# Expert chunks of three batches moved behind the attention loop, chain pieces spread over more slots, and a new order inside a step

## The edit

The chunks of batches 0, 1 and 2 are all issued behind the attention loop, between the pieces of batch 3's chain. For every batch now ScalarE scales the first two chunks of a row tile and VectorE multiplies and adds the other two straight into the result; GpSimd adds only two tiles. Their banks are four, in turn, and the transposed inputs and routing weights of every batch are kept until then (in the weight ring and in the x tiles, free by that time). The chain's pieces lie two slots apart where many were one apart. In a step TensorE now does, behind the projections of q and k, the out-projection, the weighing, the scores and last v. At the start the scales of the first three weight groups come as four rows and are spread over the partitions by a matmul; the x tile of batch 1 is turned later; and from the ninth group on weights are made one step earlier and lowered on GpSimd at the start of a step.

```diff
 def prep_step(c):
-    return FIRST - 1 if c < 3 else max(c - 5, -1) if c < 32 else c if c < 44 else c + 4
+    return FIRST - 1 if c < 3 else max(c - 5, -1) if c < 8 else c - 6 if c < 32 else c if c < 44 else c + 4
...
-CHAIN_AT = [190, 260, 330, 393]
+CHAIN_AT = [190, 263, 336, 393]
-X1T, AMAX, SMOOTH, UNSMOOTH, SW, SX = 0, 2, 3, 5, 5, 6
+X1T, AMAX, SMOOTH, UNSMOOTH, SW, SX = 0, 2, 4, 6, 6, 8
...
-FFN_AT = [[CHAIN_AT[g] + 84 + 3 * f for f in range(FS)] for g in range(2)] + [
-    [CHAIN_AT[3] + t for t in (24, 27, 33, 34, 35, 46, 47, 60)], [CHAIN_AT[3] + GATE + 1] * FS]
+FFN_AT = [[CHAIN_AT[3] + t for t in ts] for ts in (
+    (-3, -2, -1, 1, 2, 3, 6, 10), (15, 16, 17, 21, 23, 28, 31, 35), (39, 41, 43, 45, 55, 57, 63, 70),
+    (GATE + 1,) * FS)]
+SCALE_AT = [[s + 3 for s in FFN_AT[g]] for g in range(3)] + [[CHAIN_AT[3] + SHARES + 1 + f for f in range(FS)]]
+ADD_AT = [[s + 2 for s in SCALE_AT[g]] for g in range(B)]
+MIX_AT = [[s + 4 for s in FFN_AT[g]] for g in range(3)]
...
         def f_bank(g, f):
-            return last_banks[f] if g == B - 1 else spare_banks[f % 4] if g == 2 else link_ps[:, :]
+            return last_banks[f] if g == B - 1 else spare_banks[f % CHUNKS]
...
+            def add_chunks(g, j):
+                pool.wait_ge(f_scaled, HALF * (TB * g + j + 1))
+                then(pool.tensor_tensor(acc[j][:, :], acc[j][:, :], part[j][:, :], ALU.add))
+                pool.tensor_tensor(acc[j][:, 0:D], acc[j][:, 0:D], acc[j][:, D:2 * D], ALU.add).then_inc(sum_made, 1)
...
+            def mix_chunk(g, f):
+                j, c = f // CHUNKS, f % CHUNKS
+                dve.wait_ge(f_made, FS * g + f + 1)
+                for e in range(2):
+                    ins = dve.scalar_tensor_tensor(x2[g][:, j, 0:D], f_bank(g, f)[:, e * D:(e + 1) * D],
+                                                   weight[g][:, j, 2 * c + e:2 * c + e + 1], x2[g][:, j, 0:D],
+                                                   ALU.mult, ALU.add)
...
             for n in range(FIRST, STEPS + 1):        # TensorE
...
                 tail(PER * n + 2)
-                if 0 <= n + 2 < STEPS:
-                    project_v((n + 2) // 2, n % 2)
-                tail(PER * n + 3)
                 if 0 <= n - 1:
                     project_out(n - 1)
+                tail(PER * n + 3)
+                if 0 <= n < STEPS:
+                    weigh(n)
                 tail(PER * n + 4)
                 if 0 <= n + 2 < STEPS:
                     scores(n + 2)
                 tail(PER * n + 5)
-                if 0 <= n < STEPS:
-                    weigh(n)
+                if 0 <= n + 2 < STEPS:
+                    project_v((n + 2) // 2, n % 2)
...
+            pe.wait_ge(blocks_in, 16 * STAGES)       # TensorE, before the loop
+            for c in range(STAGES):
+                pe.matmul(first_banks[c], blocks, block_rows[:, c, :], start=True, stop=True).then_inc(spread_first, 1)
```

More of the change, by code:

```diff
@@ L98 @@
[L98 to L100 removed]
+X1T, AMAX, SMOOTH, UNSMOOTH, SW, SX = 0, 2, 4, 6, 6, 8
+ROWS, ROWMAX, ROUND_AT, CLIP = 14, 16, 18, 20
+ROWS_W, ROWMAX_W, ROUND_W, CLIP_W = 20, 22, 24, 26
+QTURN, QT, QTURN_W, QT_W, SPREAD, SPREAD_READ = 26, 28, 30, 32, 34, 36
+MM1, DEQ1, TANH, ACTIVE, AMAX2, SMOOTH2, UNSMOOTH2, SDW, SA = 38, 40, 42, 44, 46, 48, 50, 50, 52
@@ L101 @@
+ROWS2, ROWMAX2, ROUND2, CLIP2 = 54, 56, 58, 60
+QTURN2, QT2, SPREAD2, SPREAD_READ2 = 62, 64, 66, 68
+MM2, DEQ2, ADD2, STATS2, RSTD2, NORM2 = 69, 71, 72, 74, 75, 77
+X2T, X2HI, X2LO, GATE, READ, ROUTE, PLACES, ROUTE_EXP, SHARES = 79, 81, 82, 84, 86, 88, 89, 90, 91
+GU_NEXT, DW_NEXT = 42, 52
 GU_FIRST, DW_FIRST = 120, 124
 XT_AT = {2: 168, 3: 183}
-END = CHAIN_AT[3] + 124
-FFN_AT = [[CHAIN_AT[g] + 84 + 3 * f for f in range(FS)] for g in range(2)] + [
-    [CHAIN_AT[3] + t for t in (24, 27, 33, 34, 35, 46, 47, 60)], [CHAIN_AT[3] + GATE + 1] * FS]
@@ L109 @@
-SCALE_AT = [[s + 2 for s in FFN_AT[g]] for g in range(3)] + [[CHAIN_AT[3] + 86 + 2 * f for f in range(FS)]]
-ADD_AT = [[s + 1 for s in SCALE_AT[g]] for g in range(B)]
-STATS3_AT = [CHAIN_AT[0] + 111, CHAIN_AT[1] + 111, CHAIN_AT[3] + 72, CHAIN_AT[3] + 111]
+END = CHAIN_AT[3] + 136
+HALF = CHUNKS // 2
+FFN_AT = [[CHAIN_AT[3] + t for t in ts] for ts in (
+    (-3, -2, -1, 1, 2, 3, 6, 10), (15, 16, 17, 21, 23, 28, 31, 35), (39, 41, 43, 45, 55, 57, 63, 70),
+    (GATE + 1,) * FS)]
+SCALE_AT = [[s + 3 for s in FFN_AT[g]] for g in range(3)] + [[CHAIN_AT[3] + SHARES + 1 + f for f in range(FS)]]
@@ L112 @@
+ADD_AT = [[s + 2 for s in SCALE_AT[g]] for g in range(B)]
+ADD_AT[2][1] = CHAIN_AT[3] + SDW + 1
+MIX_AT = [[s + 4 for s in FFN_AT[g]] for g in range(3)]
+MIX_AT[2][3] = CHAIN_AT[3] + UNSMOOTH2 + 1
+STATS3_AT = [CHAIN_AT[3] + t for t in (24, 48, 78, 108)]
 RSTD3, NORM3, STORE = 1, 4, 5
-IDX_TURN, MIX_TURN, ATOMS_MM, SAME_MM = 15, 20, 24, 33
+IDX_TURN, MIX_TURN, ATOMS_MM, SAME_MM = 15, 20, 24, 34
 ZERO_AT, FFN_IN = 12, 24
@@ L118 @@
 RAW_AT = 144
-WALL_AT = 151
+WALL_AT = 157
 def program(nc, a, out):
@@ L178, in program @@
         gap, share = sb("gap", [P, TB]), sb("share", [P, TB, 2])
-        weight, second = sb("weight", [P, TB, EXPERTS]), sb("second", [P, TB, EXPERTS])
+        weight = [sb(f"weight{g}", [P, TB, EXPERTS]) for g in range(B)]
+        second = sb("second", [P, TB, EXPERTS])
         slab_words = 2 * KT * (WIDE + D + EXPERTS) + 4096 + 2 * TB * EXPERTS
@@ L223, in program @@
         x2 = [tenant(0, f"x2_{k}", [P, TB, D + EXPERTS]) for k in range(2)]
-        x2t_hi, x2t_lo = tenant(0, "x2t_hi", [P, KT, S], F32R), tenant(0, "x2t_lo", [P, KT, S], F32R)
+        x2t_hi, x2t_lo = [tenant(0, "x2t_hi0", [P, KT, S], F32R)], [tenant(0, "x2t_lo0", [P, KT, S], F32R)]
         assert places[0] <= nc.sbuf_base
+        for tiles, name, k in ((x2t_hi, "x2t_hi1", 0), (x2t_lo, "x2t_lo1", 1)):
+            tiles.append(nc.alloc_sbuf_tensor_at(name, [P, KT, S], F32R, offset=xb_at + 4 * k * TB * D))
+        for g, slot in ((2, (LOADS - RING) % RING), (3, (LOADS - RING + 1) % RING)):
+            at = ring_at + slot * 4 * 4 * KT * 256
+            x2t_hi.append(nc.alloc_sbuf_tensor_at(f"x2t_hi{g}", [P, KT, S], F32R, offset=at))
+            x2t_lo.append(nc.alloc_sbuf_tensor_at(f"x2t_lo{g}", [P, KT, S], F32R, offset=at + 4 * KT * S))
+            x2.append(nc.alloc_sbuf_tensor_at(f"x2_{g}", [P, TB, D + EXPERTS], F32, offset=at + 8 * KT * S))
         w_rows = nc.alloc_sbuf_tensor_at("w_rows", [P, TB, D], F32, offset=upper_at)
@@ L306, in program @@
             sem(n) for n in ("gate_product", "gate_read", "gap_made", "gap_exp", "weights_made"))
-        f_made, f_scaled, f_taken, added, sum_made = (
-            sem(n) for n in ("f_made", "f_scaled", "f_taken", "added", "sum_made"))
+        f_made, f_scaled, f_mixed, f_taken, sum_made = (
+            sem(n) for n in ("f_made", "f_scaled", "f_mixed", "f_taken", "sum_made"))
         result_made, stored = sem("result_made"), [sem(f"stored{k}") for k in range(2)]
@@ L334, in load_group @@
                 rows = scales[g].rearrange("(k b) f -> b k f", k=KT)[:, :, pair * 256:(pair + 1) * 256]
+            if c < STAGES:
+                eng.dma_start(block_rows[:, k, :].rearrange("b (k f) -> b k f", k=2), rows).then_inc(blocks_in, 16)
             eng.dma_start(code[k][:, :].rearrange("p (k f) -> p k f", k=2), src).then_inc(w_in[k], 16)
-            for b in range(4):
+            for b in range(4) if c >= STAGES else []:
                 eng.dma_start(scal[k][b * BLK:(b + 1) * BLK, :].rearrange("p (k f) -> p k f", k=2),
@@ L408, in _ @@
                             sp.wait_ge(result_made, g + 1 + (j if g == B - 1 else 0))
-                            sp.dma_start(out[g, j * P:(j + 1) * P, :], x2[g % 2][:, j, 0:D])\
+                            sp.dma_start(out[g, j * P:(j + 1) * P, :], x2[g][:, j, 0:D])\
                               .then_inc(stored[g % 2], 16)
@@ L426, in _ @@
                                base=0, pattern=[[-1, P]], channel_multiplier=1).then_inc(consts, 1)
+            pool.memset(blocks, 1.0).then_inc(blocks_made, 1)
+            pool.wait_ge(blocks_made, 1)
+            pool.affine_select(out=blocks, in_=blocks, compare_op=ALU.is_ge, fill=0.0, base=0,
+                               pattern=[[1, P]], channel_multiplier=-BLK).then_inc(blocks_made, 1)
+            pool.wait_ge(blocks_made, 2)
+            pool.affine_select(out=blocks, in_=blocks, compare_op=ALU.is_ge, fill=0.0, base=BLK - 1,
+                               pattern=[[-1, P]], channel_multiplier=BLK).then_inc(blocks_made, 1)
             pool.dma_start(imp_sb, a["L0_ffn_importance"]).then_inc(imp_in, 16)
@@ L581, in tail @@
                     for f in range(FS):
-                        if s == ADD_AT[g][f]:
-                            add_chunk(g, f)
+                        if f % CHUNKS == HALF - 1 and s == ADD_AT[g][f]:
+                            add_chunks(g, f // CHUNKS)
                     t = s - STATS3_AT[g]
@@ L592, in _ @@
             for n in range(FIRST, STEPS + 1):
```

(112 more changed lines are left out.)

115 lines of the change are left out of this document (42 added, 73 removed).

## What the kernel has to compute

```python
# x: [4, 256, 256]; 16 heads of 128; all float32
def attn(x):                              # weights are codes times a scale per block of 32 rows
    q, k, v = (x @ (codes * repeat(scales, 32, 0)) + b  for each of q, k, v)     # [4, 256, 2048]
    p = softmax(q @ k^T / sqrt(128))      # per head, 256 x 256
    return (p @ v) @ wo + bo
def xattn(x, guw, dw):                    # per batch: SmoothQuant linear, SiLU gate, SmoothQuant linear
    ...
def ffn(x):
    top_w, top_idx = top_k(clip(x @ gate_w.T, -50, 50), 2)
    rw = softmax(top_w)
    # 8 experts; a scattered correction to W per expert, weighted by rw
    out = x @ W.T + contrib
x = layernorm(x + attn(x))
x = layernorm(x + xattn(x, ...))
x = layernorm(x + ffn(x))
```

## The kernel as it stood

| what | before |
|---|---|
| median of 3 runs | 533.23 us |
| the profiled execution's own time, its span | 528.22 us, 526.5 us |
| TensorE busy over the span | 430.8 us (82%) |
| VectorE, ScalarE, GpSimd busy | 329.3, 302.4, 266.1 us |
| mean granted TensorE clock | 0.942 |
| first projection of q begins | 16.40 us |
| TensorE busy, 460 to 474 us and 474 to 487 us | 7.98 of 14, 8.76 of 13 us |
| TensorE busy, 487 to 500 us and 500 to 513 us | 8.65 of 13, 7.78 of 13 us |

### Profiler output for the unedited kernel

How to read it: one execution, slowest core, us unless ns; L and a number is a source line. 1 busy time by engine, 2 the same in 40 slices (tenths; PEclk the granted TensorE clock), 3 DMA queues, 4 the chain that set the end, 5 groups by cost and what they waited for, 6 DMA issues and landing times.

```text
span 526.5 us, 9125 instructions
## 1 busy us (share of the span) xinstructions
PE 430.8 (82%) x3121; PEld 402.9 (77%) x3121; DVE 329.3 (63%) x762; ACT 302.4 (57%) x784; POOL 266.1 (51%) x341
## 2 busy tenths in 40 slices
PE   1679998889899979979979889897987886356665
PEld 1569997789898979969979878787987775255454
DVE  1366759777677657758778674587676537443335
ACT  2265444666676689658676655675664655344321
POOL 3173314787877667645445414483551545314324
PEclk9999889999999989989999999998998999968768
DMA  7538993443546651025433300124241000000000
GB/s 177 120 74 211 160 214 101 82 96 90 114 96 136 180 164 20 2 70 79 111 87 88 81 1 1 40 72 102 79 81 42 0 2 20 2 1 0 1 20 20
DMA packets 42093, 39.96 MB, mean 76 GB/s; under 512 B 7344, under 2 KB 40568, under 8 KB 41592
## 3 DMA queue, kind: packets, MB, share of 16 engines
q1 hardware_dynamic: 38736, 37.12, 30.1%
q0 software_dynamic: 2624, 1.72, 2.0%
q10 hardware_dynamic: 688, 0.55, 0.4%
HBM read 36.15 MB, written 3.22 MB: 75 GB/s over the span
## 4 chain that ended last, share of the span: by engine, by line
PE 48%; DVE 14%; POOL 13%; ACT 11%; issue 8%; DMA 4%; SPq 1%; ACTq 0%; POOLq 0%; DVEq 0%
PE qk_ps L621 3%; PE ptp L680 3%; POOL w_lo L454 3%; PE qk_ps L623 3%; PE qk_ps L622 3%; POOL prob L467 3%; ACT prob L1027 3%; PE out_ps L621 2%; PE link L621 2%; PE score L621 2%; PE out_ps L622 2%; PE score L623 2%; PE score L622 2%; PE out_ps L623 2%; PE o_ps L621 2%
## 5 line engine op out<-in xcount | busy, mean ns | idle before, releaser
L467 POOL TENSOR_SCALAR prob<-prob,rinv 128x256 f32<-128x256 f32 x128 | 78.9, 638 | 131.5 <-DVE rinv L1267 131.2
L454 POOL TENSOR_TENSOR w_lo<-code,w_hi 128x512 fp32r<-128x512 f32 x55 | 77.9, 1416 | 53.4 <-ACT w_hi L1006 53.1
L621 PE MATMUL qk_ps<-xt_hi,w_hi 128*128 128x256 f32 x256 | 80.7, 315 | 20.3 <-DVE qk_lo L1273 8.8
L1273 DVE SCALAR_TENSOR_TENSOR qk_lo<-qk_ps,bias,qk_hi 128x256 fp32r<-128x256 f32 x128 | 55.9, 478 | 50.5 <-ACT qk_hi L1037 50.2
L623 PE MATMUL qk_ps<-xt_hi,w_lo 128*128 128x256 f32 x256 | 74.5, 291 | 0.0
L622 PE MATMUL qk_ps<-xt_lo,w_hi 128*128 128x256 f32 x256 | 74.4, 291 | 0.0
L1045 ACT ACTIVATE o_hi<-o_ps,bias 128x256 fp32r<-128x256 f32 x64 | 30.6, 479 | 72.2 <-PE o_ps L623 72.2
L1037 ACT ACTIVATE qk_hi<-qk_ps,bias 128x256 fp32r<-128x256 f32 x128 | 54.1, 479 | 26.5 <-PE qk_ps L623 26.3
L621 PEld LDWEIGHTS qk_ps<-xt_hi,w_hi 128*128 128x128 f32 x256 | 50.7, 198 | 23.5 <-DVE qk_lo L1273 10.1
L1027 ACT ACTIVATE prob<-score,negmax 128x256 f32<-128x256 f32 x128 | 60.1, 481 | 6.3 <-DVE negmax L1285 6.3
L1285 DVE TENSOR_REDUCE negmax<-score 128x2 f32<-128x512 f32 x64 | 43.8, 685 | 22.0 <-PE score L623 21.7
(11 more groups left out here) (290 smaller groups left out, 1322.5 us busy)
## 6 DMA issues: line engine op xcount, KB each, us to landing
code<-in_L_attn_wq_codes SPq DMA_DIRECT2D x14, 256.0 KB, 2.5
scal<-in_L_attn_wq_scales SPq DMA_DIRECT2D x56, 64.0 KB, 3.6
code<-in_L_attn_wv_codes SPq DMA_DIRECT2D x14, 256.0 KB, 2.5
scal<-in_L_attn_wv_scales SPq DMA_DIRECT2D x56, 64.0 KB, 3.3
code<-in_L_attn_wo_codes SPq DMA_DIRECT2D x14, 256.0 KB, 2.7
scal<-in_L_attn_wo_scales SPq DMA_DIRECT2D x56, 64.0 KB, 2.4
code<-in_L_attn_wk_codes SPq DMA_DIRECT2D x13, 256.0 KB, 2.6
scal<-in_L_attn_wk_scales SPq DMA_DIRECT2D x52, 64.0 KB, 3.8
```

Source lines behind the costliest of these rows:

```text
L454: pool.tensor_tensor(weights(c, w_lo_sb), code[c % STAGES][:, :], weights(c, w_hi_sb).bitcast(F32), ALU.subtract).then_inc(w_lo["pool"], 1)
L467: pool.tensor_scalar(prob[n % 2][:, q, :], prob[n % 2][:, q, :], rinv[n % 2][:, q:q + 1], 1.0, ALU.mult, ALU.mult).then_inc(prob_made, 1)
L621: pe.matmul(dst, lh, rh, start=start, stop=False)
L1273: dve.scalar_tensor_tensor(qk_lo[n % 2][:, m, :], qk_ps[:, m, :], bias[:, at:at + 1], qk_hi[n % 2][:, m, :].bitcast(F32), ALU.add, ALU.sub ...
```

## Timing with the edit

The kernel now needs 9.9% less time.

| | before | after |
|---|---|---|
| median | 533.62 us (529.86 to 535.82, 4 runs) | 484.63 us (478.26 to 486.91, 4 runs) |
| ratio after to before, 95% interval | | 0.901 [0.890, 0.912] |
| span of the profiled execution | 526.5 us | 484.9 us |
| TensorE busy over the span | 430.8 us (82%) | 429.6 us (89%) |
| granted clock | 0.942 | 0.955 |

The kernel is 49 us faster; 26 us had been forecast. By them the gain is 53 us. TensorE does the same work (430.8 and 429.6 us), so what went is waiting.

A forecast was written before the change was run, and what follows sets the result against it. The prediction took TensorE, with the waits of its in-order list, to set the loop's pace. It summed 533 - 29 (loop) - 3 (start) - 5 (order, spacing) + 11 (behind the loop) = 507 us, likely between 491 and 524.

The forecast's parts named there:

- The loop's chunk steps: Attention loop: taking sixteen chunks out saves 26 us of matmuls and some 6 us of bank waits, counted as 29 us.
- The start: Before the first projection, which began at 16.4 us: fewer scale loads and batch 1's x turned later save 3 us.
- The wrong step: Outside the move: 3 us for the start, 5 us for new order and chain spacing, no term for weight making.
- The 5 us for order and spacing: In the loop: more work between weighing and out-projection, and chain pieces two slots apart, wait less: 5 us.
- Behind the loop: forecast 11 us more: After the loop: returning chunks mostly meet idle time, but overruns delay the chain and batch 2's chain ends later: 11 us charged.
- The reason: Behind the loop: 26 us of matmuls at full clock meet about 22 us of TensorE idle time in short chain gaps.
- about 22 had been counted: TensorE's idle time between the loop's end and batch 3's routing, about 22 us, to take the moved matmuls.
- The eight chunks at the end: At the kernel's end: a busier TensorE should be granted more clock, which shortens these chunks too; no separate size.
- The way to a slower kernel that I had named: Behind the loop: half clock stays, sixteen chunks land whole on batch 3's chain (52 us); about 550 us; slower chance 0.05.

## Looking back

### Why the direction was right and the size was wrong

**The main cause, by experiment.** The expert product comes in chunks of six matmuls of 512 columns. Sixteen chunks left a loop in which TensorE had no room and went to a stretch in which it waited. With those chunks alone put back in the loop of the changed kernel, in one bank, it took 506.7 us in place of 484.6: 22 us more by the medians, 27 by the means of the runs nearest the fastest. With order, spacing and weight making set back and only the move and the start kept, it took 487.3 us, against 533.6 before. In the loop the chunks cost 34.5 us, more than their own work: 96 matmuls at the 0.235 us between two of them at full clock are 22.6 us, and TensorE waited another 13.9 us for the bank to be read. Behind the loop, five of every six of their matmuls cost 4.5 us by the trace of the changed kernel and by the means, 8.2 us by the medians, and next to nothing (83.48 against 83.44 and 84.46 us) beside two kernels that differ from it in the loop only.

The two ways to measure the move don't agree: about 47 us together with the start and with three chains started later, where the rest is old, and 22 to 27 us alone, where the rest is new. In the traces steps 31 to 63 differ by 43.4 us in the first case and by 34.5 in the second. (A step is one head of one batch in the attention loop; there are 64.) So the move is the largest part of the gain, but the parts depend on each other and don't add up.

**The loop's chunk steps: forecast 29 us, measured 29.0, in part by luck.** Between steps 43 and 49 the two traces drew 11.2 us apart and between steps 55 and 60 17.8 us. The forecast took steps with chunks for 9.4 us, against 5.1 elsewhere, and counted 26 us of matmuls and 6 us of waits, less a part that chains would keep. It had read its rows wrongly: the 20 matmuls in the window from 395 to 421 us are only those on the high part of the weights, the low part has 10 more. So 101 matmuls and not 111 are the steps' own, and a step takes 10.3 us and not 9.4; steps 56 to 60 took 10.1 us in the mean and steps 44 to 49 8.9. I took 1.64 us for a chunk from two starts in the chain; the timeline has 1.40 us (412.75 to 414.15). So the matmuls are 22.6 and not 26 us, and the waits for the bank before were 5.0 and 6.5 us, not 6 together. Put back in the changed kernel, the chunks cost the loop 34.5 us.

**The start: forecast 3 us, measured 7.0.** The first head was 4.1 us earlier (34.12 to 30.02) and the second another 2.9. With the old order alone put back, step 1 took 9.43 us against 7.44, so 2.0 of the latter are the order's.

**The wrong step: 8 us for all of the change that is not the move; the making of the weights was put at nothing.** The forecast gave 3 us to the start and 5 us to the new order and spacing, and no term to the weights made a step earlier and lowered at the start of a step, nor to the wall build (the making of the expert weights) six slots later. Start, step 25 and the steps of chains without chunks gained 25.6 us in this pair of traces, where 8 had been forecast. With the weight making and the wall build set back alone the kernel took 491.3 us: 6.7 us more by the medians, 10.7 by the means, and its steps 1 to 31 took 11.2 to 11.5 us more than in two kernels whose loop up to there is that of the changed one. Before, TensorE waited for lowered weights 4.1 us from 50 to 120 us and 2.7 us from 120 to 235 us, and steps 13, 17 and 21 took 6.1 to 6.5 us where the undisturbed ones took 4.75; and in step 25 (9.1 us) ScalarE waited for the read of the table, with the eviction of q and k behind it in its list. After, none of these waits is left. In this pair of traces steps 7 to 24 gained 8.7 us and step 25 4.4. The page before had them: idle time before the first product of q and k was 20.3 us, the largest of the matmul lines that it showed, and I did not ask what it was.

The 5 us for order and spacing were not found: with the old order alone the kernel took 477.5 us, no more than the changed one, with the old spacing alone 482.8. The undisturbed steps took 4.75 us before and after, with either order.

**Steps 4 to 6 lost 8.9 us.** They took 24.7, 25.5 and 27.0 us in the three traces with the old making of the weights and 28.6 to 33.6 us in the five with the new one. So a part of this may be a price of the change and not chance; no run separates the two.

**A further 8.4 us in steps 26 to 43 and 5.8 in 50 to 55 and 61 to 63** were not forecast either. They hold chain pieces, not chunks. The one that can be named is step 33, 9.47 us before: TensorE waited 3.5 us for the first norm of batch 0. It took 6.36 us after. With all but the move and the start set back, and that chain started 14 slots later, the step took 5.60 us, and 5.59 with the old spacing alone and the same later start. An input that has been ready for a while costs nothing there, whether pieces lie one or two slots apart. How the rest divides was not measured; single runs of these kernels spread by 5 to 9 us, as much as the parts.

**Behind the loop: forecast 11 us more, measured 12.7** in this pair of traces (75.25 to 87.96), and 82.99 us, 7.7 more, in the kernel with only the move and the start; with only the order or only the weight making put back it was 8.2 and 9.2 more. The reason held. TensorE was busy for 43.1 of 75.3 us before and 64.4 of 88.0 after, and the extra work filled gaps in batch 3's chain. (From 453 to 506.3 us TensorE had been idle for 25.0 us before; about 22 had been counted.) The eight chunks at the end took no less time, though: from the routing product to the end 20.2 us before and 20.7 after, at clocks of 0.84 and 0.83, since the gap in front of them (waiting for the second norm) is still there.

**What the clock did.** In the stretch behind the loop the mean granted clock was 0.77 before, with TensorE busy for 57% of it, and 0.87 to 0.93 in the five kernels that have all the chunks' matmuls there. With sixteen of the chunks in the loop it was 0.76, with those thinned to one matmul each 0.74. Matmuls of 512 columns follow each other there at 0.43 or at 0.24 us, the half and the full clock. So the added matmuls pay back a part of themselves: with 80 of them left out the stretch was not shorter than in two of the kernels that had them. The Trainium skill ("TensorE: Matmul & The Clock Gate", What's actually happening) says that the clock knows only 1.2 and 2.4 GHz and follows how busy the engine has been. By that rule a busier TensorE is granted more clock, and the trace agrees (0.74 to 0.77 with few chunks there, 0.87 to 0.93 with all). The way to a slower kernel that I had named, all sixteen chunks at half clock on the chain, did not come about.

**The sum.** The loop's gain in this pair is 29.0 in the chunk steps, 7.0 at the start, 4.4 in step 25 and 14.2 in the other steps of chains, with 0.2 lost from step 2 to step 24 (8.7 gained, 8.9 lost): 54.3 us up to step 63's read of the weighted values, where 37 had been forecast. Less 12.7 behind, 41.6 us of span. I took terms from one execution of 528.2 us and put them on a median of 533. Between the medians and these spans there are 7 us (49 against 41.6) that belong to no term: the profiled executions lie at the bottom of the runs before and at the top of those after.

### What to carry to other kernels

Work without a deadline (here: products whose result only goes out) was cheapest where the busiest engine already waited; look for the stretch with the lowest busy share and clock, and check whether the buffers can be kept until then. In the full loop here, such work cost its own time plus the wait for its output bank to be read by engines that had other things first in their lists. And when a trace is read for a forecast, sum the idle time in front of the busiest engine's instructions by releaser over the whole span: each releaser that the change touches needs a term of its own. A count by the name of one tile misses the matmuls on its sister tile: here it showed 20 of 30.

### What the runs showed of the hardware

- With the sixteen chunks in the loop, one bank for all of them cost TensorE 13.9 us of waiting, about 0.9 us a chunk and 3.0 us at most; 11.0 us of it were waits for VectorE's reads. With four banks in turn behind the loop TensorE's waits of this kind came to 0.6 us in all, for the read of another product out of a bank. A chunk of 512 float columns fills one bank: "One matmul output ≤ one bank" in the Trainium skill ("PSUM — Partial Sum Buffer", The four PSUM rules). The trace agrees in that each chunk in the loop began only when the one before had been read.
- A matmul of 512 columns with new weights each time took 0.235 us from start to start at full clock and 0.43 us at half, one of 256 columns 0.118 us.
- Loads of 64 KB of scales that were issued while 2 MB of zeros were being written to the table (20 to 25 us) took long to land, with the old and the new kernel: their medians by group were up to 19.6 us after and 20.5 before, where the medians over the whole execution are 2.4 to 3.8 us. Steps 4 to 6 together took between 24.7 and 33.6 us in the eight traces. That the write is the cause was not tested.
